# The token mixer's products in column halves, one first load, and a shorter warm-up

**Profile.** One profiled execution on the slowest core, in us unless ns is written; L12 is line 12 of the kernel. 1 busy time (PEld: TensorE's weight loads), 2 busy tenths in 40 slices (PEclk: granted clock), 3 DMA queues, 4 the chain that ended last, 5 costly groups with the idle time before them and its releaser, 6 DMA issues.

```text
span 107.2 us, 2816 instructions
## 1 busy us (share of the span) xinstructions
PE 99.7 (93%) x1000; PEld 86.8 (81%) x1000; DVE 71.3 (67%) x286; ACT 63.5 (59%) x186; POOL 51.5 (48%) x87
## 2 busy tenths in 40 slices
PE   5799999999989999999988799998999999999990
PEld 4488798989878889988777688886799899998670
DVE  1107787786876787773651869898886965665761
ACT  5036984937654666665418577675775657767520
POOL 1106700000778598888004082396968769553300
PEclk9999999999999999999999999999999999999999
DMA  2897800000000000000000000000000010011122
GB/s 65 246 346 228 337 29 6 0 3 0 3 0 6 0 0 0 6 0 0 0 6 0 0 12 0 0 0 0 6 0 0 0 49 30 22 52 54 50 73 73
DMA packets 3182, 4.57 MB, mean 43 GB/s; under 512 B 480, under 2 KB 2400, under 8 KB 3168
## 3 DMA queue, kind: packets, MB, share of 16 engines
q1 hardware_dynamic: 2160, 2.61, 7.6%
q10 hardware_dynamic: 1008, 1.78, 5.0%
HBM read 3.34 MB, written 1.05 MB: 41 GB/s over the span
## 4 chain that ended last, share of the span: by engine, by line
PE 79%; DVE 6%; ACT 4%; DMA 3%; issue 3%; POOLq 1%; POOL 1%; SPq 0%; DVEq 0%
PE banks L705 11%; PE banks L607 8%; PE banks L699 8%; PE banks L679 7%; PE banks L646 6%; PE banks L636 5%; PE banks L802 4%; PE banks L663 4%; PE banks L820 4%; DMA xt_in<-in_x_t 3%; PE banks L765 3%; PE banks L619 3%; PE banks L589 3%; PE banks L845 2%; PE banks L781 2%
## 5 line engine op out<-in xcount | busy, mean ns | idle before, releaser
L479 POOL TENSOR_TENSOR probs<-probs,inverse 128x256 f32<-128x256 f32 x30 | 18.0, 616 | 21.6 <-DVE inverse L1114 21.2
L510 POOL TENSOR_SCALAR hidden<-first,ident_columns 64x260 f32<-64x260 f32 x16 | 19.7, 1228 | 18.0 <-DVE first L1207 17.1
L943 ACT ACTIVATE probs<-negated,lowest 128x256 f32<-128x256 f32 x48 | 23.9, 499 | 7.2 <-DVE negated L1100 7.1
L951 ACT ACTIVATE probs_t<-banks 128x512 f32<-128x512 f32 x22 | 13.1, 594 | 8.6 <-PE banks L679 8.6
L705 PE MATMUL banks<-probs_t,v 128*128 128x256 f32 x56 | 15.0, 391 | 0.3 <-ACT probs_t L951 0.3
L1114 DVE RECIPROCAL inverse<-total 128x1 f32<-128x1 f32 x48 | 7.5, 159 | 9.4 <-ACT probs L943 8.9
L679 PE MATMUL banks<-ident_columns,probs 128*128 128x128 f32 x88 | 13.2, 273 | 0.0
L1100 DVE TENSOR_SCALAR_CACHE_REDUCE negated<-banks 128x256 f32<-128x256 f32 x32 | 12.1, 415 | 0.6 <-issue 0.2
L705 PEld LDWEIGHTS banks<-probs_t,v 128*128 128x128 f32 x56 | 9.9, 190 | 2.0 <-ACT probs_t L951 0.7
L679 PEld LDWEIGHTS banks<-ident_columns,probs 128*128 128x128 f32 x88 | 10.5, 141 | 0.6
L1106 DVE TENSOR_SCALAR_CACHE_REDUCE negated<-banks,v 128x256 f32<-128x256 f32 x16 | 7.1, 482 | 4.5 <-PE banks L646 4.5
(11 more groups left out here) (115 smaller groups left out, 203.2 us busy)
## 6 DMA issues: line engine op xcount, KB each, us to landing
out<-stream SPq DMA_DIRECT2D x7, 128.0 KB, 1.9
rows<-in_x_rows ACTq DMA_DIRECT2D x1, 768.0 KB, 6.9
xt_in<-in_x_t SPq DMA_DIRECT2D x1, 512.0 KB, 5.8
constants<-in_constants SPq DMA_DIRECT2D x1, 450.0 KB, 6.1
layer<-in_layer ACTq DMA_DIRECT2D x1, 256.5 KB, 4.1
xt_in<-in_x_t SPq DMA_DIRECT2D x2, 128.0 KB, 3.4
xt_in<-in_x_t SPq DMA_DIRECT2D x1, 256.0 KB, 4.1
rows<-in_x_rows ACTq DMA_DIRECT2D x1, 256.0 KB, 4.7
```

The lines of the kernel that those rows point to most:

```text
L479: pool.tensor_tensor(probs[:, half(job), tile, :], probs[:, half(job), tile, :], inverse[:, at, tile:tile + 1].to_broadcast([TILE, TOKENS] ...
L510: pool.tensor_scalar(halves(hidden[HC:C, half(job), side]), strided(first[own, half(job)], SUMS, -SUMS, SUMS), column["b1n"][own], 0.0, AL ...
L943: nc.scalar.activation(probs[:, half(job), tile, :], negated[:, half(job), tile, :], ACT.Exp, bias=lowest[:, half(job), tile:tile + 1], sc ...
L951: nc.scalar.activation(flat(probs_t[:, half(job)]), probs_t_bank, ACT.Copy).then_inc(probs_t_ready, 1)
```

**Old kernel.**

- median of 3 runs: 108.6 us (108.35 to 108.71)
- the profiled execution: its time: 109.03 us
- the profiled execution: its span: 107.2 us
- TensorE busy: 99.7 us, 93% of the span
- VectorE, ScalarE, GpSimd busy: 71.3, 63.5, 51.5 us
- TensorE's share of the chain that ended last: 79%
- granted TensorE clock in all slices: full

**Computes.**

```python
# layers 0 and 2, per image (hw = 256, CQ = 16)
q = einsum('bhwc,cd->bhwd', x, Wq) + bq
k = einsum('bhwc,cd->bhwd', x, Wk) + bk
attn = softmax(einsum('bnd,bmd->bnm', q, k))
v = einsum('bhwc,cd->bhwd', x, Wv) + bv
x = gamma * einsum('bnm,bmc->bnc', attn, v) + x

# layer 1
xh = dht2d(x)                       # over channels, then over columns
xn = roll(flip(xh))                 # the partner of each frequency
o1k, o1n = relu(block_products(xh, xn, w1) + b1)
o2k, o2n = block_products(o1k, o1n, w2) + b2
y = shrink(o2k + o2n, 0.01)
x = dht2d(y) / (W * C) + x

# layer 3: group norm, then
attn = softmax(q @ k.T / sqrt(C)); x = attn @ v @ wo + bo + x
```

**Change tried.** In the slots where only the mixer works (12 to 15), each of its products but the turning transposes is issued as two of 64 weight columns, for output rows 0 to 63 and 64 to 127; the second product was so before. The turns of images 1 and 2 are made together in the slot of image 1, those of 3 and 4 in that of image 3. The first load of SyncE's queue holds the padded query and key weights of layer 0, the columns of biases and gains, and image 0; the identity matrix comes in a load of its own, the values' weights and biases of layer 0 in one each. The same weights of layer 2 ride with that layer's other values. The warm-up has products of 256, 256 and 128 columns instead of three of 256. The first values' products wait for their weights only, not for the bias.

```diff
-WARM_UP = 3
+WARM_UP = [TOKENS, TOKENS, TILE]
...
+WHOLE, BY_HALVES = (slice(0, C),), (slice(0, C // 2), slice(C // 2, C))
+
+def array_columns(slot):
+    between = mixes(job_at(slot, 0)) and by_age(slot, 4, 3) is None
+    return BY_HALVES if between else WHOLE
+
+def turned_at(job):
+    if 0 < job.image < BATCH // 2 + 1:
+        return (job.image, job.image + 1) if job.image % 2 else ()
+    return (job.image,)
...
+EARLY = 2 * GROUP + len(COLUMNS) + MEMBERS
...
+        early = sb("early", [C, EARLY + BATCH * TOKENS])
+        plain0 = early[:, 0:2 * GROUP]
+        column = {n: early[:, 2 * GROUP + k:2 * GROUP + k + 1] for k, n in enumerate(COLUMNS)}
+        places = early[:, EARLY - MEMBERS:EARLY]
+        xt_in = early[:, EARLY:].rearrange("p (i t) -> p i t", i=BATCH)
...
-            begin, end = XT_LOADS[k]
-            engine.dma_start(flat(xt_in[:, begin:end]),
-                             x_t_d[:, begin * TOKENS:end * TOKENS]).then_inc(xt_loaded[k], 16)
+            begin, end = (EARLY * (i > 0) + i * TOKENS for i in XT_LOADS[k])
+            engine.dma_start(early[:, begin:end], early_d[:, begin:end]).then_inc(
+                xt_loaded[k], 16)
...
         def _(sp):
-            sp.dma_start(plain[:, :, :, :], plain_d).then_inc(plain_loaded, 16)
             for k in range(len(XT_LOADS)):
                 load_xt(sp, k)
...
         def _(pe):
+            def product(parts, out_rows, weights, moving):
+                for own in parts:
+                    mm = nc.tensor.matmul(out_rows[own], weights[:, own], moving, start=True,
+                                          stop=True)
+                return mm
...
-                    pe.wait_ge(weights_ready[job.layer], 2)
+                    pe.wait_ge(weights_ready[job.layer], 1)
...
-                    mm = nc.tensor.matmul(sums_and_differences[:, :, at:at + pairs],
-                                          rows[:, i, tile, :],
-                                          halves(views["forward"][:, 2 * at:2 * (at + pairs)]),
-                                          start=True, stop=True)
+                    mm = product(parts, sums_and_differences[:, :, at:at + pairs],
+                                 rows[:, i, tile, :],
+                                 halves(views["forward"][:, 2 * at:2 * (at + pairs)]))
...
             def slot(now):
+                parts = array_columns(now)
...
                 if mixes(back3):
-                    turn(back3)
-                    backward_tokens(back3)
+                    for i in turned_at(back3):
+                        turn(Job(MIXER, i))
+                    backward_tokens(back3, parts)
...
-            for _ in range(WARM_UP):
-                nc.tensor.matmul(banks[:, 0, 0:TOKENS], warm_up[:, 0:C], warm_up[:, :],
+            for width in WARM_UP:
+                nc.tensor.matmul(banks[:, 0, 0:width], warm_up[:, 0:C], warm_up[:, 0:width],
                                  start=True, stop=True)
-            pe.wait_ge(plain_loaded, 16)
...
-            act.dma_start(ident_columns[:, :], ident_columns_d).then_inc(ident_loaded, 16)
+            act.dma_start(values0[:, 0:C], values0_d[:, 0:C]).then_inc(values0_loaded, 16)
             act.wait_ge(warm_up_ready, 1)
             nc.scalar.activation(act_warm[:, :], warm_up[:, 0:1], ACT.Exp)
-            act.dma_start(values0[:, :], values0_d).then_inc(values0_loaded, 16)
-            act.wait_ge(ident_loaded, 16)
+            act.dma_start(values0[:, C:2 * C], values0_d[:, C:2 * C]).then_inc(bias0_loaded, 16)
+            act.dma_start(ident, ident_d).then_inc(ident_loaded, 16)
+            act.wait_ge(xt_loaded[0], 16)
...
-            dve.wait_ge(ident_loaded, 16)
+            dve.wait_ge(xt_loaded[0], 16)
             gated_values(0)
```

More of the change, by code:

```diff
@@ L176, with build @@
            "gamma0", "gamma2", "bq0", "bk0", "bq2", "bk2"]
+EARLY = 2 * GROUP + len(COLUMNS) + MEMBERS
 def prepared_until(slot):
     return sum(len(names) for now, names in PREPARED.items() if now <= slot)
-def build(nc, x_rows_d, x_t_d, ident_columns_d, constants_d, plain_d, values0_d, values_d,
+def build(nc, x_rows_d, early_d, ident_d, constants_d, values0_d, values_d,
           blocks_d, layer3_d, out):
@@ L196, in sem @@
             return ctx.enter_context(nc.semaphore(name))
[L198 to L202, removed]
+        ident = sb("ident", [C, C])[:, :]
+        early = sb("early", [C, EARLY + BATCH * TOKENS])
[3 more added lines that the diff above has]
+        xt_in = early[:, EARLY:].rearrange("p (i t) -> p i t", i=BATCH)
         constants = sb("constants", [C, sum(CONSTANT_WIDTHS)])
@@ L207, in build @@
             at += width
-        plain = sb("plain", [C, 2, 2, GROUP])
         values0 = sb("values0", [C, 2 * C])
-        values = sb("values", [C, 3 * C])
+        values = sb("values", [C, 3 * C + 2 * GROUP])
+        plain2 = values[:, 3 * C:3 * C + 2 * GROUP]
         blocks = sb("blocks", [C, 2, 3, BS])
@@ L230, in build @@
         act_warm = sb("act_warm", [C, 1])
-        xt_in = sb("xt_in", [C, BATCH, TOKENS])
         rows = sb("rows", [TILE, BATCH, TILES, C])
@@ L333, in build @@
         ident_loaded = sem("ident_loaded")
-        plain_loaded = sem("plain_loaded")
-        values0_loaded = sem("values0_loaded")
+        values0_loaded, bias0_loaded = sem("values0_loaded"), sem("bias0_loaded")
         values_loaded = sem("values_loaded")
@@ L445, in attention_rows @@
             def attention_rows():
-                pool.wait_ge(ident_loaded, 16)
+                pool.wait_ge(xt_loaded[0], 16)
                 for row, name in ((bq3_rows, "bq3"), (bv3_rows, "bv3")):
@@ L470, in mixer_matrices @@
                 pool.wait_ge(diagonal_ready, 6)
+                pool.wait_ge(ident_loaded, 16)
                 pool.tensor_tensor(i_plus_b[:, :], diagonal[:, 1, 1], ident,
@@ L596, in project_pair @@
                 if job == Job(MIXER + 1, 0):
+                    pe.wait_ge(values_loaded, 16)
                     pe.wait_ge(z_ready, BATCH)
@@ L603, in project_pair @@
                     for which in range(2):
+                        weights = (plain2 if job.layer else plain0)[:, which * GROUP:][:, 0:GROUP]
                         for group in range(GROUPED):
@@ L608, in project_pair @@
                                 qk_bank[at:at + GROUP, which, i],
-                                plain[:, job.layer // 2, which],
-                                source[:, tile * TILE:(tile + 1) * TILE], start=True, stop=True)
+                                weights, source[:, tile * TILE:(tile + 1) * TILE], start=True,
+                                stop=True)
                 mm.then_inc(u_psum, PAIR)
@@ L752, in mix_last, with forward_tokens @@
                 mm.then_inc(last_mixed, 1)
-            def forward_tokens(job):
+            def forward_tokens(job, parts):
                 i = job.image
@@ L764, in forward_tokens, with first_product @@
                     pairs = HALF[tile]
-                    mm = nc.tensor.matmul(sums_and_differences[:, :, at:at + pairs],
-                                          rows[:, i, tile, :],
-                                          halves(views["forward"][:, 2 * at:2 * (at + pairs)]),
-                                          start=True, stop=True)
+                    mm = product(parts, sums_and_differences[:, :, at:at + pairs],
+                                 rows[:, i, tile, :],
+                                 halves(views["forward"][:, 2 * at:2 * (at + pairs)]))
                     at += pairs
                 mm.then_inc(z_psum, 1)
-            def first_product(job):
+            def first_product(job, parts):
                 i = job.image
@@ L780, in first_product @@
                 b = w_bank
[L781 to L784, removed]
+                product(parts, b[:, 0:SUMS], mixer[:, 0], z[:, half(job), 0:SUMS])
+                product(parts, b[:, SUMS:FREQ], mixer[:, 1],
+                        z[:, half(job), SUMS:FREQ]).then_inc(w_psum, 1)
             def second_product(job):
@@ L806, in second_product, with backward_channels @@
                 mm.then_inc(y_psum, 1)
-            def backward_channels(job):
+            def backward_channels(job, parts):
                 i = job.image
@@ L819, in backward_channels @@
                 for tile in range(TILES):
-                    mm = nc.tensor.matmul(g_bank(job)[:, tile * C:(tile + 1) * C],
-                                          y[:, half(job), tile * TILE:(tile + 1) * TILE],
-                                          views["cas"], start=True, stop=True)
+                    mm = product(parts, g_bank(job)[:, tile * C:(tile + 1) * C],
+                                 y[:, half(job), tile * TILE:(tile + 1) * TILE], views["cas"])
                 mm.then_inc(g_psum, 1)
@@ L838, in turn, with backward_tokens @@
                                         ident)
-            def backward_tokens(job):
+            def backward_tokens(job, parts):
```

(24 more changed lines are left out.)

**Effect.** The kernel now needs 1.3% less time.

| | before | after |
|---|---|---|
| median, first comparison (4 runs each) | 108.66 us (108.35 to 109.24) | 107.21 us (107.06 to 107.55) |
| ratio, first comparison | | 0.9865, 95% interval 0.9815 to 0.9914 |
| ratio, longer comparison on one chip (12 runs of after) | | 0.9931, 95% interval 0.9900 to 0.9963 |
| profiled execution: time, span | 109.03 us, 107.2 us | 107.06 us, 105.3 us |
| TensorE busy in the profile | 99.7 us | 98.4 us |

The change makes the kernel faster: by 1.45 us in the first comparison's medians, by about 0.75 us (0.0069 of 108.5) in the longer one. The forecast was 107.8 us with a range of 107.2 to 108.5. The first median lies at its low edge, and the ratio on 108.6 us gives 107.13, just outside. Ratios and means leave out executions in the disturbed, longer state, which the medians still contain.

A forecast was written before the change was run, and what follows sets the result against it. TensorE was taken to bound the kernel at the start and in the mixer: 108.6 - 0.3 (start) - 0.5 (mixer) = 107.8 us, range 107.2 to 108.5.

The forecast's parts named there:

- 0.5 us for the mixer: Slots 12 to 15: fewer passages between halves and whole products leave about 1.0 of 1.6 us; 0.5 to 0.6 us gained.
- 0.3 for the start: First projection: image 0 and small weights in one load land 0.4 to 0.5 us sooner; 0.3 us counted as gain.
- let the first transfer land 0.4 to 0.5 us sooner: Start: the joint load is issued 0.44 us sooner and holds 173 KB where two loads held 192 KB.
- each passage: Mixer slots: a switch from whole products into halves costs 0.16 us, back 0.2, so 0.36 us a slot.
- the forecast's rival: Mixer: a pair of halves takes 0.25 us for 0.225, some 32 pairs lose 0.8 us; 108.9 us; slower has chance 0.08.
- the passages that remain: Slots 12 to 15 after: into halves three times, back to whole twice, last way out to quarters; about 1.0 us.
- an earlier start gains only half: First projection pair: if TensorE's rate, about half its later one, rises at the same moment as before, half the gain remains.
- the next bound: Mixer slots: GpSimd works 2.58 us of a slot's 2.80; the mean slot becomes about 2.66, so the gain is allowed.

The follow-up runs named there:

- the repeat: The changed kernel unchanged, run again on the same chip as the mixer's part alone: 107.61 us median of 12 runs, ratio 0.9931.

**Why the forecast was right in kind and short in size.**

**The main causes.** Two parts of like size made the kernel faster. In slots 12 to 15, where only the mixer works, TensorE no longer passes between half products and whole ones in each slot: the four slots together take 10.44 or 10.45 us for 11.17, in all four traces that have the whole change there. And the first projection starts at 3.67 us instead of 4.6 to 4.7, as its data comes in the first transfer of its queue. With both parts, two comparisons gave ratios of 0.9865 (4 runs each) and 0.9931 (12 runs of the changed kernel); with the mixer's part alone the kernel took 108.27 us and with both 107.61 on the same chip; with the start's part alone the ratio was 0.9968 with an interval that reaches 1.0008. The forecast of 107.8 us (0.5 us for the mixer, 0.3 for the start) failed first in the start: it let the first transfer land 0.4 to 0.5 us sooner and counted half of that, where it landed 1.4 us sooner and the first medians' 1.45 us leave about 0.7 for the start. The second term too small is the mixer's, 0.5 for a measured 0.73.

**The mixer: the mechanism was right, and shown.** The forecast said that a product issued as two of 64 columns (halves) costs no more than a whole one when its neighbours are halves too, and that TensorE pays for each passage, 0.16 us from whole products into halves and 0.2 back. In a run of their kind, two pairs of halves take 0.44 to 0.45 us, as do two whole products (0.45); the forecast's rival, halves slower by themselves at 0.25 us a pair, is out. With all products in halves but each image's turn (two transposes, which stay whole) in its own slot, the four slots took 11.02 us, so 0.58 of the 0.73 us hang on making the turns of two images together. The Trainium skill (TensorEngine Tiling (Array Packing), Key Properties) says that changing the tiling mode drains the engine. The traces fit that, with 0.12 to 0.2 us for each change; they show the price and not the drain.

**The mixer: the size was low.** The forecast counted 0.5 to 0.6 us and entered 0.5; the traces show 0.73. The term that was mis-sized is the passages that remain: about 1.0 us, of it 0.88 for three passages in at 0.16 and two back at 0.2, and 0.16 for the last one, to products in quarters. The traces show 0.69 us in place of the 0.88: the two joint turns cost 0.15 and 0.17 us more than in a whole run (0.59 and 0.61 for 0.44), the way back into halves 0.12 twice (1.47 for three sets of 0.45), and the first entry 0.13. Coming back to whole products is cheaper before transposes than it was before the first product, 0.15 to 0.17 us instead of 0.2.

**The start: the landing was mis-sized.** The first projection needs image 0 and the small weights. The forecast took the 0.44 us by which one load for both is issued sooner, and next to nothing for its bytes (173 thousand, which are 169 KB, for 192 KB), and got 0.4 to 0.5 us. The joint load landed at about 3.2 us, 1.4 us sooner than image 0 had at 4.60. The bytes were not what it hung on: 169 KB in first place took 2.5 us from issue to landing in the changed kernel, while 128 KB in second place had taken 3.4. The first transfers of the queues with the old start (64 KB, 73 KB) took 2.1 and 2.3 us in one trace and 2.6 and 2.8 in another, so the size of a first transfer counts for little. The Trainium skill (DMA: Bandwidth & Descriptors, Anatomy of one DMA — SWDGE (gpsimd) path) gives about 2.0 us fixed cost per transfer plus its bytes at full bandwidth, for transfers that GpSimd issues. These are issued by SyncE; by the same formula an estimate for 173 thousand bytes is 2.4 us, close to the 2.5 us here, while the 3.4 us in second place lie far above it. Image 1, in second place behind the joint load, took 2.6 us; whether it was the place in the queue, the longer rows of the new load or the smaller transfers on the other queue was not tried apart. The landing's lead is not used up either: the warm-up, though shortened, ends at 3.67 us and now sets the start. With the long warm-up back the first projection began at 4.10 us and all that followed was 0.43 us later in the trace; a loss of time by it (107.46 us, ratio 0.9899) was not found.

**The start: what it is worth varies.** The forecast warned that an earlier start gains only half if TensorE speeds up at a fixed moment. No such moment was common to the runs: over the eight traces the matmuls turned short anywhere from about 4.2 us to past 7.1. The first pair's matmuls begin at 421 ns each and turn to 270 at about 4.6 us in one profiled execution of the changed kernel; with the same start, instruction for instruction, they and the values' products were still at 421 ns at 7 us in two others. The first values' products, on which layer 0's run of work hangs, ended at 6.29, 6.05, 7.53 and 7.52 us in four traces with the new start (mean 6.85), at 7.75 and 7.32 in two with the old one (mean 7.54). The means differ by 0.69 us, about the 0.66 us between the medians with and without the new start, though with so few traces that is weak support. Filling the pause of TensorE ahead of its first projection with a fourth warm-up product, in the kernel before, did not bring the speed at 4.6 us, and the kernel took 109.26 us (ratio 1.0043).

The times on record show two kinds of execution with the new start. In 16 of 42 timed in the later comparisons the mean granted clock of the span is below 1.000 (0.995 to 0.999), and in each of the four kernels every one of these is longer than every other execution of the same kernel, by 0.8 to 1.0 us in the mean; the two traces with the late start are of that kind. With the old start no such split is seen. All four executions of the first comparison were of the shorter kind, of twelve in the repeat only four (mean 107.00 us, the other eight 107.87, the mixer's part alone 108.11). So the 1.45 us of the first medians was in part luck. That the longer comparison's 0.75 us is near the forecast's 0.8 is luck too, since its terms for the landing and for the passages were both off.

**What stays open.** The mixer's part alone, timed, gave 0.4 us (0.1 to 0.7) where all traces show 0.73 and nothing behind it takes it back. Another pair of runs fits the whole: on one chip the start's part alone had a mean of 108.40 us, the changed kernel with the long warm-up 107.67, 0.73 us less, though four of ten against two of ten were of the longer kind and the second starts 0.43 us later. The start's spread between executions (6.05 to 7.53 us in the traces) can hide such amounts in 10 or 12 runs; that this is the reason was not shown. Nor was it shown what decides the kind of an execution, or why the fourth warm-up product cost time.

**What to carry to other kernels.**

When a product in column halves stands alone between whole products, the passages around it cost more than a whole product (0.35 us for 0.22 here): either issue the neighbours in halves too, which costs nothing by itself, or gather what must stay whole. Put all that the first product needs into the first transfer of a queue; the warm-up then decides when the first product starts, but whether a shorter one gains time was not shown here. With a start that varies by a microsecond from execution to execution, read a small gain from stretches of the trace that lie behind it, and do not believe the median of four runs.

**What the hardware showed that I had not expected.**

The same instructions at the same times ran at two speeds. The matmuls of line L640 in the changed kernel, from the windows 4.2 to 4.5 and 4.6 to 5.2 us:

```profile
L640 PE MATMUL banks<-early x16: 391/421/421, 3.8 to 4.5; 128*32 128x128 f32 x16
...
L640 PE MATMUL banks<-early x20: 270/293/421, 4.2 to 4.9; 128*32 128x128 f32 x20
```

and those of the values' products in the kernel with the turns in their own slots, from the window 6.6 to 7.4 us:

```profile
L667 PE MATMUL banks<-vw,early x5: 407/421/421, 6.3 to 7.1; 128*128 128x128 f32 x5
```

TensorE was busy without a pause from 1.17 us on in both. Eight of these products took 1.99 us there and 1.09 in the changed kernel, a ratio of 1.8, near that of the two levels of the clock, 2.4 and 1.2 GHz. That it was the clock is inferred and not shown: the column of the granted clock reads 1.00 (the full level) for every window of both starts. The mean over the span, 0.997 in the slow one, does not show it either; it comes from the last slice of that execution's page, where TensorE has ended (0.50 from about 106.4 us on; the last product ended at 104.6). Each digit is a fortieth of the span, 9 for 90% or more:

```profile
PEclk9999999999999999999999999999999999999998
```

The Trainium skill (TensorE: Matmul & The Clock Gate, What you observe) says that the moment of the transition differs from run to run, by half a microsecond to either side; here it differed by well over two.

Joining also had room to spare in GpSimd: its eight operations took 9.84 us in the four slots before and 9.15 after, so by its busy time the engine that I had as the next bound would have allowed mean slots of 2.3 us.
